# Turning the experts' rows: VectorE 32x32 blocks in place of TensorE transposes

## The diff under test

Per visit, VectorE transposes sixteen blocks: one instruction takes a block of 32 slots by 32 columns of D from each of the four tiles and both halves of D (32 partitions, 256 values each) and writes it turned into an SBUF tile xT. The sixteen are spread over three steps of the visit two before the one they serve and three of the visit before it (for the first one, over four steps). ScalarE's rounding of x_hi moves to the fourth and fifth step of the visit and reads SBUF; x_lo reads SBUF as well. The two PSUM banks and TensorE's transposes are gone. Scaling and scattering of the outputs move back by one step.

```diff
 def turn_positions():
-    table = {}
+    rounds, blocks = {}, {}
     for n, (e, h) in enumerate(VISITS[:-1]):
+        at = [AT[e, h, m] for m in range(M)]
+        if n == 0:
+            shares, first_round = ((at[0], 4), (at[1], 4), (at[2], 4), (at[3], 4)), 4
+        else:
+            before = [AT[(*VISITS[n - 1], m)] for m in range(M)]
+            shares = ((before[5], 2 if n > 1 else 0), (before[6], 3), (before[7], 3), (at[0], 3 if n > 1 else 4),
+                      (at[1], 3), (at[2], 2 if n > 1 else 3))
+            first_round = 3
         for k in range(KD):
-            table[AT[e, h, 2 * k + 1]] = (n + 1, k)
-    return table
+            rounds[at[first_round + k]] = (n + 1, k)
+        done = 0
+        for q, share in shares:
+            blocks[q] = (n + 1, range(done, done + share))
+            done += share
+    return rounds, blocks
...
-TURNS = turn_positions()
+TURNS, BLOCKS = turn_positions()
...
-            at = q + 5 + part
+            at = q + 6 + part
...
-        adds[max(at + 1, q + 7)] = LAST[q]
+        adds[max(at + 1, q + 8)] = LAST[q]
...
+        xT = arena.take("xT", [P, KD, HS])
...
-        xT_ps = [bank(f"ex_xT_ps{k}") for k in range(KD)]
...
                 if n >= 3:
-                    pool.wait_ge(x_turned, KD * (n - 3) + KD)
+                    pool.wait_ge(x_turned, 4 * 4 * (n - 2))
...
             def round_x(n, k):
-                act.wait_ge(x_turned, KD * (n - 1) + k + 1)
-                act.activation(x_hi[n % 2][:, k, :], xT_ps[k][:, :], ACT.Copy).then_inc(x_hi_done, 1)
+                act.wait_ge(x_turned, 4 * 4 * n)
+                act.activation(x_hi[n % 2][:, k, :], xT[:, k, :], ACT.Copy).then_inc(x_hi_done, 1)
...
-                dve.tensor_tensor(x_lo[n % 2][:, k, :], xT_ps[k][:, :], x_hi[n % 2][:, k, :].bitcast(F32), ALU.subtract
+                dve.tensor_tensor(x_lo[n % 2][:, k, :], xT[:, k, :], x_hi[n % 2][:, k, :].bitcast(F32), ALU.subtract
                                   ).then_inc(x_done, 1)
+
+            def turn_blocks(n, some):
+                src = keep["x_wide"][n % 2][:, :, :].rearrange("p t (k f) -> p t k f", k=KD)
+                dst = xT[:, :, :].rearrange("p k (t s) -> p t k s", t=TS)
+                for ij in some:
+                    i, j = slice(32 * (ij // 4), 32 * (ij // 4) + 32), slice(32 * (ij % 4), 32 * (ij % 4) + 32)
+                    if ij == 0:
+                        dve.wait_ge(rows_in[n % 2], 64 * (n // 2 + 1))
+                        if n >= 2:
+                            dve.wait_ge(x_done, KD * (n - 1))
+                    dve.transpose(dst[j, :, :, i], src[i, :, :, j]).then_inc(x_turned, 1)
...
                 if q - 1 in TURNS:
                     split_x_lo(*TURNS[q - 1])
+                if q in BLOCKS:
+                    turn_blocks(*BLOCKS[q])
...
-            def turn_rows(n, k):
-                if k == 0:
-                    pe.wait_ge(rows_in[n % 2], 64 * (n // 2 + 1))
-                if n >= 2:
-                    pe.wait_ge(x_done, KD * (n - 2) + k + 1)
-                for t in range(TS):
-                    ins = pe.transpose(xT_ps[k][:, t * P:t * P + P], x_rows[n % 2][t][:, k * P:k * P + P], ident[:, :])
-                ins.then_inc(x_turned, 1)
-
...
-                if q in TURNS:
-                    turn_rows(*TURNS[q])
```

More of the change, by code:

```diff
@@ L1604, in bank @@
             return ctx.enter_context(nc.psum_tensor(name, [P, 512], F32))
-        ident, slot_row, consts = keep["ident"], keep["slot_row"], keep["consts"]
+        slot_row, consts = keep["slot_row"], keep["consts"]
         w_in, w_hi, w_lo, stash = (keep[n] for n in ("w_in", "w_hi", "w_lo", "stash"))
@@ L1853, in flamingo_layer @@
     dying = Arena(nc, stash_at, tables.at)
-    keep["x_rows"] = [[tables.take(f"x_rows{p}{t}", [P, D]) for t in range(TS)] for p in range(2)]
+    keep["x_wide"] = [tables.take(f"x_rows{p}", [P, TS, D]) for p in range(2)]
+    keep["x_rows"] = [[wide[:, t, :] for t in range(TS)] for wide in keep["x_wide"]]
     for name in ("x_hi", "x_lo"):
```

## What the kernel has to compute

```python
expert_in = jnp.take_along_axis(x[:, None, :, :], idx[..., None], axis=2)
h = jax.nn.gelu(jnp.einsum('becd,edf->becf', expert_in, w1) + b1[None, :, None, :])
expert_out = jnp.einsum('becf,efd->becd', h, w2) + b2[None, :, None, :]
out = out.at[jnp.arange(b)[:, None, None], idx].add(gates[..., None] * expert_out)
```

## Baseline

| | before |
|---|---|
| median of 3 runs | 1130.53 us (1127.94 to 1132.1) |
| profiled execution: its own time | 1127.83 us |
| profiled execution: span | 1126.0 us |
| TensorE matmul busy | 1083.9 us, 96% |
| TensorE weight load busy | 946.9 us, 84% |
| VectorE busy | 549.3 us, 49% |
| ScalarE busy | 707.1 us, 63% |
| GpSimd busy | 666.6 us, 59% |

### Profiler output for the unedited kernel

How to read it: one execution, slowest core, us unless ns; L and a number is a source line. 1 busy time by engine, 2 the same in 40 slices (tenths; PEclk the granted TensorE clock), 3 DMA queues, 4 the chain that set the end, 5 groups by cost and what they waited for, 6 DMA issues and landing times.

```text
span 1126.0 us, 23991 instructions
## 1 busy us (share of the span) xinstructions
PE 1083.9 (96%) x9224; PEld 946.9 (84%) x9224; DVE 549.3 (49%) x1049; ACT 707.1 (63%) x1303; POOL 666.6 (59%) x665
## 2 busy tenths in 40 slices
PE   8999999999998879999999999999999999999996
PEld 7778878877777669888999999999999999999996
DVE  5556556578655645555534334433344333443332
ACT  3565666666524658777766666666666666666654
POOL 3234444433354856577786777667776677666744
PEclk9999999999999999999999999999999999999998
DMA  3122222212343324355454444434444344443423
GB/s 93 32 77 82 82 82 82 77 49 60 95 149 111 118 70 95 97 106 90 111 99 99 95 91 97 98 85 95 91 97 100 83 97 92 96 100 82 89 30 38
DMA packets 110321, 98.94 MB, mean 88 GB/s; under 512 B 12800, under 2 KB 104064, under 8 KB 110208
## 3 DMA queue, kind: packets, MB, share of 16 engines
q1 hardware_dynamic: 85632, 63.82, 19.1%
q0 software_dynamic: 24576, 33.57, 18.5%
HBM read 71.92 MB, written 25.43 MB: 86 GB/s over the span
## 4 chain that ended last, share of the span: by engine, by line
PE 55%; issue 3%; DVE 1%; ACT 1%; POOL 1%; POOLq 0%; ACTq 0%
PE ex_hidden_ps L1795 25%; PE out_ps L1803 14%; PE first_bank L1803 14%; PE ex_xT_ps L1781 2%; DVE h_lo L1759 1%; POOL out_x L1675 1%; ACT h_hi L1724 0%; ACT hidden L1716 0%; POOL w_lo L1656 0%; POOLq L1596 0%; ACT hidden L1719 0%; ACT o_rows L1707 0%; ACT w_hi L1696 0%; DVE o_sum L1752 0%; ACT ex_x_hi L1700 0%
## 5 line engine op out<-in xcount | busy, mean ns | idle before, releaser
L1759 DVE TENSOR_TENSOR h_lo<-hidden,h_hi 128x512 fp32r<-128x512 f32 x248 | 220.5, 891 | 406.3 <-ACT h_hi L1724 406.2
L1716 ACT ACTIVATE hidden<-ex_hidden_ps,consts 128x512 f32<-128x512 f32 x224 | 154.0, 687 | 178.9 <-PE ex_hidden_ps L1795 176.5
L1656 POOL TENSOR_TENSOR w_lo<-w_in,w_hi 128x512 fp32r<-128x512 f32 x120 | 172.1, 1453 | 141.9 <-ACT w_hi L1696 141.4
L1675 POOL DMA_INDIRECT out_x<-o_rows,slot_row x128 | 210.5, 1645 | 52.2 <-issue 33.0
L1795 PE MATMUL ex_hidden_ps<-ex_x_hi,w_hi 128*128 128x512 f32 x448 | 180.7, 403 | 0.9 <-PEq L182 0.9
L1795 PE MATMUL ex_hidden_ps<-ex_x_lo,w_hi 128*128 128x512 f32 x448 | 177.1, 395 | 0.0
L1795 PE MATMUL ex_hidden_ps<-ex_x_hi,w_lo 128*128 128x512 f32 x448 | 175.2, 391 | 0.0
L1724 ACT ACTIVATE h_hi<-hidden 128x512 fp32r<-128x512 f32 x248 | 157.0, 633 | 23.6 <-ACT hidden L1716 1.5
L1803 PE MATMUL out_ps<-w_hi,h_hi 128*128 128x256 f32 x512 | 144.9, 283 | 2.2 <-DVE h_lo L1759 1.2
L1803 PE MATMUL out_ps<-w_hi,h_lo 128*128 128x256 f32 x512 | 144.8, 283 | 0.0
L1803 PE MATMUL out_ps<-w_lo,h_hi 128*128 128x256 f32 x512 | 144.6, 283 | 0.0
(11 more groups left out here) (216 smaller groups left out, 2263.6 us busy)
## 6 DMA issues: line engine op xcount, KB each, us to landing
w_in<-in_w SPq DMA_DIRECT2D x272, 128.0 KB, 2.2
recip_rows<-slot_index_scratch SPq DMA_DIRECT2D x64, 128.0 KB, 2.7
x_in<-in_x SPq DMA_DIRECT2D x16, 256.0 KB, 2.8
x_scratch<-x SPq DMA_DIRECT2D x32, 128.0 KB, 1.7
out_x<-x_out SPq DMA_DIRECT2D x16, 256.0 KB, 2.2
x_rows<-x_scratch,slot_row POOLq DMA_INDIRECT x128, 2.8
recip_rows<-in_w SPq DMA_DIRECT2D x16, 128.0 KB, 2.3
b<-in_b SPq DMA_DIRECT2D x16, 128.0 KB, 3.2
```

Of the source, the lines that this page charges most:

```text
L1656: pool.tensor_tensor(w_lo[e % 2][:, m, :], w_in[m % W_RING][:, :], w_hi[e % 2][:, m, :].bitcast(F32), ALU.subtract).then_inc(w_done, 1)
L1675: pool.indirect_dma_start(out=dram["out"], out_offset=bass.IndirectOffsetOnAxis(ap=slot_row[:, e, TS * h + t:TS * h + t + 1], axis=0), in_ ...
L1716: act.activation(hidden[q % 2][:, :], hidden_ps[f % 2][:, :], ACT.Gelu_apprx_tanh, bias=consts[:, e, m:m + 1]).then_inc(gelu_done, 1)
L1759: dve.tensor_tensor(h_lo[q % 4][:, :], hidden[q % 2][:, :], h_hi[q % 4][:, :].bitcast(F32), ALU.subtract).then_inc(h_done, 1)
```

## A guess before measuring

The prediction took TensorE to bound the expert stage: 54 turns of 0.44 us save 23.8 us, less 1 us, with VectorE's added work hidden, so 1130.5 - 22.8 = 1107.7 us; predicted 1108 us, range 1103 to 1116.

## On the chip

New time over old: 0.996, so close to no change.

The changed kernel takes 1124.76 us (median of 9 runs, 1123.03 to 1126.38), the kernel before in the same job 1129.35 us (1126.14 to 1132.1): ratio 0.996, 95% interval 0.9945 to 0.9974. That is 4.6 us faster where 22.8 were forecast. The profiled execution has 1123.89 us and a span of 1122.1 us.

What follows compares the result with a forecast made beforehand.

Steps and rivals of the forecast that it cites:

- TensorE sets the pace, so 54 turns of 0.44 us come off its path: Expert stage: TensorE bounds it; removing two turns in each of 27 visits saves 54 x 0.44 = 23.8 us.
- the forecast took off 1: Between 430 and 500 us TensorE idles 3.5 of 70 us, so some turns save less: 1 us deducted.
- A block takes at most about 0.425 us, and VectorE keeps room: VectorE: 432 blocks, 0.425 us each at most; work per 22.5 us visit rises from 9.2 to 16 us.
- Blocks delay h_lo by 0.9 to 1.7 us, h_lo ends about 3 us ahead, so that is absorbed: VectorE: two to four blocks delay the next h_lo, hidden by its 3 us lead and 2 us idle per step.
- x_lo may stretch from 0.68 to 0.89 us: VectorE: x_lo, now reading SBUF, may slow from 0.68 to h_lo's 0.89 us, hidden from the path.
- GpSimd's order stays, since the scatters move past no weight split: GpSimd's queue: moving the scatters leaves its order as it was; no time was charged for this.
- The strongest other side: VectorE: blocks contending with GpSimd's subtractions take 1.0 us each, adding about 49 us, 1180 us; slower was given 0.07.

## Looking back

### Why the prediction was wrong

The main cause first: the gain that was forecast exists, and most of it is lost because VectorE's subtraction for h_lo, with both operands in SBUF, is held up while GpSimd subtracts for the weights. The change brings the two together in worse places: of 248 h_lo, 8 take over 3.3 us, where 2 did before. With the activated hidden units in PSUM, so that h_lo reads only one SBUF operand, and everything else as changed, the kernel took 1101.7 us instead of 1124.8. With GpSimd's weight subtractions cut to a sixteenth of their columns instead, the changed kernel took 1101.6 us and the kernel before 1122.0 instead of 1128.9: the conflict cost 7 us before the change and 23 us after it.

**TensorE sets the pace, so 54 turns of 0.44 us come off its path: right in size for the later visits.** A visit of the full stretch went from 23.41 to 22.56 us, 0.85 us for two turns, wherever nothing else intervened. With GpSimd's subtractions shortened in both kernels the change brought 20.3 us, against 22.8 forecast. In the first four visits, whose steps are interleaved, it then brought only 1.1 us (125.9 to 124.8), where their eight turns are 3.5 us and the forecast took off 1.

**A block takes at most about 0.425 us, and VectorE keeps room: nearly right.** The 432 blocks took 0.436 us on average and at most 0.443, also beside GpSimd's subtractions. With seven eighths of the turning left out, and a block at 0.203 us, the second to fourth visits stayed as slow as they were (111.1 us against 110.7); the first kept 16 whole blocks, so it tells nothing.

**Blocks delay h_lo by 0.9 to 1.7 us, h_lo ends about 3 us ahead, so that is absorbed: the step that failed.** The delay was taken as the blocks' own length, and h_lo at its mean of 891 ns. But the mean hid two kinds: in the kernel before, the median is 0.69 us and the longest, beside GpSimd's subtractions, 3.63; in the changed one the longest is 5.52. And the 3 us hold in the later visits only: in the kernel before, the median time from the end of an h_lo to the first output product of its step is 3.24 us there, but 1.86 us in the first four visits, where the loss lies. In the first visit four blocks (1.83 us) push an h_lo, which before was through in 0.69 us, onto a row of three weight subtractions; it takes 4.61 us and TensorE stands for 3.02 us. TensorE's idle time in the first four visits rose from 4.9 us (132.7 less 127.8 busy) to 14.0 (141.9 less 127.9). After two of the three longest idle stretches, of about 3 us each, the granted clock fell to its lower level (0.91 over 20 us each), up to another 3.6 us. So the first four visits lost 9.2 us where four pairs of turns should have saved 3.5. The blocks' own delay is the small part of it: with GpSimd's subtractions shortened, TensorE idles 1.5 us in these visits with the blocks and 0.06 us without.

The Trainium skill's page "Advanced Engine Details and Errata", section "GPSIMD Details", says that GpSimd shares a read and a write interface with VectorE, and that it conflicts with VectorE's instructions that have two SBUF inputs. The traces agree: h_lo takes 0.69 us with one operand in PSUM and up to 5.52 us with both in SBUF, and x_lo went from 0.68 us, reading PSUM, to 1.24 us on average, reading SBUF (0.71 with GpSimd's subtractions shortened), while the blocks, with one input, stayed at 0.436 us.

**x_lo may stretch from 0.68 to 0.89 us: mis-sized.** It measured 1.24 us, for the same reason. It costs nothing by itself: with h_lo freed, x_lo at 1.55 us left TensorE hardly waiting.

**GpSimd's order stays, since the scatters move past no weight split: wrong.** The positions in the interleaved steps depend on where the turns stand, so several scatters there moved by three or four steps, some of them close behind the fetches, and the weight subtractions piled up in rows of three. With the scatters alone moved, in the kernel before, this cost 0.43% (1134.9 against 1131.0 us). In the later visits the scatters start a step later, and that does take them past one weight subtraction. Before, it stood between the scatters and the fetches:

```profile
813.47 1.56 POOL L1675 DMA_INDIRECT out_x<-o_rows,slot_row  x1 [0.30 <-issue]
814.46 1.88 POOL L1656 TENSOR_TENSOR w_lo<-w_in,w_hi 128x512 fp32r<-128x512 f32 x1
816.50 1.29 POOL L1664 DMA_INDIRECT x_rows<-x_scratch,slot_row  x1 [0.16 <-issue]
```

After, four scatters and four fetches stand back to back:

```profile
798.90 1.55 POOL L1687 DMA_INDIRECT out_x<-o_rows,slot_row  x1 [0.30 <-issue]
800.76 1.01 POOL L1676 DMA_INDIRECT x_rows<-x_scratch,slot_row  x1 [0.30 <-issue]
```

In eight visits the weight subtraction behind the fetches that follow ended just too late. The chain of waits after shows one:

```profile
846.36 1.01 POOL x_rows L1676
...
851.72 1.31 POOL w_lo L1668
853.03 0.04 issue
853.08 1.66 PE ex_hidden_ps L1811 x6
854.73 1.42 PE first_bank L1819 x12
856.16 1.39 PE ex_hidden_ps L1811 x6
```

TensorE waits 0.18 us for it, and the six hidden products then take 1.66 instead of 1.39 us: 0.43 to 0.45 us in each of eight visits, 3.5 us. That goes away with the scatters put back, with the blocks made small, and with either way of taking the conflict away (22.56 us in nearly all later visits); the scatters moved alone, in the kernel before, didn't cause it (538.5 us for these visits, as before). The last visit lost 0.8 to 0.9 us in every run with the scatters moved. Putting the scatters back in the changed kernel did not save the whole: it took 1123.6 us, since the first four visits then took 147.6 us.

**The strongest other side** named GpSimd's subtractions, but laid them on the blocks, which they don't touch, rather than on h_lo and x_lo, which they do.

What stays open is why the first four visits are worse with the scatters back. The runs show that h_lo then meets other rows of subtractions, that TensorE idles 16.5 us there instead of 14.0 and that its granted clock falls four times instead of twice, but not what sets which rows an h_lo meets.

### What to carry to other kernels

Before work is moved onto an engine, look at the spread of what is there already, not at the mean: a mean of 0.89 us that is 0.69 alone and 3.6 in a crowd tells of a conflict that a new order can multiply. Here a VectorE subtraction with both operands in SBUF took up to 5.52 us beside GpSimd's subtractions, and with one operand in PSUM never more than 0.69; the two banks that the change itself set free were worth more (23 us) than the turns (20.3). When a schedule table is derived from another, print both tables before claiming that the order stays.

### What the runs showed of the hardware that was not expected

A row of GpSimd subtractions back to back held an h_lo with both operands in SBUF for the whole row: in the changed kernel it took up to 1.83 us with one, 3.87 with two and 5.52 with three, and each of those over 3 us ended 0.56 us after the row's last subtraction. An h_lo that by the records started 0.31 us before a row (425.88 against 426.19 us) still ended only after its last subtraction, though the starts on GpSimd are rough.

GpSimd's issuing of a scatter went from a median of 1.58 us before to 1.77 after. The blocks alone don't make this: with the same blocks it was 1.58 us with the scatters put back and 1.56 with the hidden units in PSUM. No run isolates why.
